# Mask by a 32-bit shift, a reordered first phase and 16 matmuls ahead of the scores

## What was changed

The mask tile becomes `drop`, in float32: 1.0 where a chunk is to be dropped and 0.0 where it is kept. VectorE shifts each pair of bf16 elements of E, read as one 32-bit integer, right by the bits of `drop` read as an integer. GpSimd's near tile is made from `drop` by a subtraction and a comparison. In the first phase TensorE does not wait for the constants; K's banks are doubled, the four V blocks of a quarter share one bank; half 0 of the second head's Q is projected in quarter 1, with its weights loaded there; the tables' load is issued after the third piece of X. The first 16 fed matmuls run ahead of the first scores, and the plan feeds three jobs in the first head instead of four, one job fewer being in the list.

```diff
@@ -54,14 +55,19 @@
 
 def _items(q):
 
-    return [("K", 0)] + [("Q", 0)] * (q % 2) + [("K", 1)] + [("V", x) for x in range(4)]
+    return [("K", 0)] + [("Q", 0)] * (q % 2) + [("K", 1)] + [("Q", 1)] * (q == 1) + [("V", x) for x in range(4)]
 
 
 ITEMS = [(q, kind, x) for q in range(4) for kind, x in _items(q)]
 NFIRST = len(ITEMS)
 
 FIRST_ROPES = [item for item in ITEMS if item[1] != "V"]
-FIRST_BANK = {("K", 0): 0, ("K", 1): 1, ("Q", 0): 2, ("V", 0): 4, ("V", 1): 5, ("V", 2): 6, ("V", 3): 7}
+
+
+def _first_bank(q, kind, x):
+
+    return {"K": 2 * x + q % 2, "Q": 7 if x or q == 3 else 4, "V": 5 + q % 2}[kind]
+
 
 
 def _jobs():
@@ -74,7 +80,7 @@
             jobs += [("V", g, q, 6 * g + 1) for q in range(4)]
         for x in range(4):
             if g or x:
-                jobs += [("Q", 4 * g + x, hf, 6 * g + 2 + x) for hf in range(2)]
+                jobs += [("Q", 4 * g + x, hf, 6 * g + 2 + x) for hf in range(2) if g or x > 1 or hf]
     return jobs
 
 
@@ -86,9 +92,9 @@
 RING = [b for b in range(4, NBLOCK) if b != 6]
 BLOCK_END = {b: j for j, (kind, g, x, b) in enumerate(JOBS)}
 Q_READY = {g: ROPES[j + 1] for j, (kind, g, x, b) in enumerate(JOBS) if kind == "Q" and x == 1}
-Q_READY[0] = len(FIRST_ROPES)
-
-PER_HEAD = [4, 3, 3, 3] + [4] * (NH - 4)
+Q_READY[0] = FIRST_ROPES.index((3, "Q", 0)) + 1
+
+PER_HEAD = [3, 3, 3, 3] + [4] * (NH - 4)
 
 
 
@@ -108,11 +114,14 @@
 FEED_SHARE = {7: 5.0, 0: 1.7, 6: 4.2, 1: 2.5, 5: 3.8, 2: 2.9, 4: 3.4, 3: 3.3}
 
 
+AHEAD = 16
+
+
 def _plan():
 
     feed, ends, rots = [], {}, {}
-    j, m = 0, 0
-    target = 0.0
+    j, m = 0, AHEAD
+    target = AHEAD / 32
     total = sum(FEED_SHARE.values())
     tail = False
     for n in range(NSTEP + 4):
@@ -344,27 +353,30 @@
         for k in range(8):
             te.wait_ge(s[f"xk_in{8 * q + k}"], 16)
             for kind, x in _items(q):
-                bank = t.ps[FIRST_BANK[kind, x]]
-                w = {("K", 0): t.wb[0], ("K", 1): t.wk1, ("Q", 0): t.wq0}.get((kind, x), t.wb[1])
-                sem = {("K", 0): "w_in0", ("K", 1): "w_in3", ("Q", 0): "w_in2"}.get((kind, x), "w_in1")
+                bank = t.ps[_first_bank(q, kind, x)]
+                w = {("K", 0): t.wb[0], ("K", 1): t.wk1, ("Q", 0): t.wq0,
+                     ("Q", 1): (t.wq1a, t.wq1b)[k // 4]}.get((kind, x), t.wb[1])
+                sem = {("K", 0): "w_in0", ("K", 1): "w_in3", ("Q", 0): "w_in2", ("Q", 1): "w_in4"}.get((kind, x), "w_in1")
                 if k % 4 == 0 and x < 2 and q < 2:
                     te.wait_ge(s[sem + "ab"[k // 4]], 16)
-                if k == 0 and kind == "V" and q > 0:
-                    te.wait_ge(s["v0_ev"], 4 * (q - 1) + x + 1)
-                if k == 0 and kind == "K" and q > 0:
-                    te.wait_ge(s["rope_ok"], FIRST_ROPES.index((q - 1, kind, x)) + 1)
+                if k == 0 and kind == "V" and x == 0 and q > 1:
+                    te.wait_ge(s["v0_ev"], q - 1)
+                if k == 0 and kind == "K" and q > 1:
+                    te.wait_ge(s["rope_ok"], FIRST_ROPES.index((q - 2, kind, x)) + 1)
                 if k == 0 and kind == "Q" and q > 1:
-                    te.wait_ge(s["rope_ok"], FIRST_ROPES.index((q - 2, kind, x)) + 1)
+                    te.wait_ge(s["rope_ok"], FIRST_ROPES.index((q - 2, "Q", 1)) + 1)
                 for ch in range(4 * k, 4 * k + 4):
                     if kind == "V":
-                        ins = te.matmul(bank[:, 0:128], t.X[:, q, ch, x * 128:(x + 1) * 128],
-                                        w[:, ch * 128:(ch + 1) * 128], start=(ch == 0), stop=(ch == 31))
+                        ins = te.matmul(bank[:, x * 128:(x + 1) * 128], t.X[:, q, ch, x * 128:(x + 1) * 128],
+                                        w[:, ch * 128:(ch + 1) * 128], start=(ch == 0 and x == 0), stop=(ch == 31),
+                                        skip_group_check=True)
                     elif kind == "K":
                         ins = te.matmul(bank[:], w[:, ch * 128:(ch + 1) * 128], t.X[:, q, ch, :],
                                         start=(ch == 0), stop=(ch == 31))
                     else:
 
-                        ins = te.matmul(bank[:], w[:, ch * 128:(ch + 1) * 128], _own(t, q // 2, ch),
+                        at = ch % 16 if x == 1 else ch
+                        ins = te.matmul(bank[:], w[:, at * 128:(at + 1) * 128], _own(t, q // 2, ch),
                                         start=(ch == 0), stop=(ch == 31))
                 if k == 7:
                     ins.then_inc(s["st_mm"], 1)
@@ -385,7 +395,7 @@
         for m in range(_count(kind)):
             ch = m % 32
             if x == 0 and m in (0, 16):
-                te.wait_ge(s[sem + "ab"[m // 16]], need)
+                te.wait_ge(s[f"w_in{place % 2}" + "ab"[m // 16]], 16 + 32 * (place // 2 + 1))
             if kind == "V":
                 ins = te.matmul(bank[:, (m // 32) * 128:(m // 32 + 1) * 128],
                                 t.X[:, x, ch, (m // 32) * 128:(m // 32 + 1) * 128], w[:, ch * 128:(ch + 1) * 128],
@@ -435,6 +445,8 @@
         last = a == len(_halves(i)) - 1
         if k >= 2:
             te.wait_ge(s["exp_ok"], k - 1)
+        if k == 1:
+            te.wait_ge(s["rope_ok"], len(FIRST_ROPES))
         for c in range(0, width, 512):
             wd = min(512, width - c)
             ins = te.matmul(ps[:, c:c + wd], q, kk[:, a * 1024 + c:a * 1024 + c + wd],
@@ -464,12 +476,14 @@
 
 
 def pe_program(te, t, s):
+    pe_start(te, t, s)
     te.wait_ge(s["const"], 16 * CONST_DMAS)
+    te.wait_ge(s["v0_ev"], 4)
     te.wait_ge(s["ones"], 1)
-    pe_start(te, t, s)
-    te.wait_ge(s["v0_ev"], 16)
     feed = pe_projection(te, t, s)
     part = pe_partial(te, t, s)
+    for m in range(AHEAD):
+        next(feed)
     for n in range(NSTEP + 4):
         if n < NSTEP:
             pe_scores(te, t, s, n)
@@ -645,8 +659,8 @@
     if i:
         if MASKED[n]:
             v.wait_ge(s["wm_ok"], MASKED[n])
-        v.scalar_tensor_tensor(t.M01[:, 0:nch], t.Cm[:, 0:nch], t.t8[:, 7:8], t.initb[:, 0:nch],
-                               ALU.is_ge, ALU.max).then_inc(s["m01_ok"], 1)
+        v.scalar_tensor_tensor(t.drop[:, 0:nch], t.Cm[:, 0:nch], t.t8[:, 7:8], t.initb[:, 0:nch],
+                               ALU.is_lt, ALU.mult).then_inc(s["drop_ok"], 1)
 
 
 def dve_inverse(v, t, s, n):
@@ -658,21 +672,21 @@
 
 def dve_mask(v, t, s, n):
     i = _unit(n)
-    v.wait_ge(s["m01_ok"], MASKED[n + 1])
+    v.wait_ge(s["drop_ok"], MASKED[n + 1])
     for kt0, nt in _mids(i):
         v.wait_ge(s["exp_ok"], HALF[n] + 1 if kt0 + nt <= 8 else HALF[n + 1])
         e = t.E[(HALF[n] + kt0 // 8) % 4]
-        part = e[:, 0:nt * 128].rearrange("p (c k) -> p c k", k=16)
-        v.tensor_tensor(part, part, t.M01[:, kt0 * 8:(kt0 + nt) * 8].to_broadcast([128, nt * 8, 16]),
-                        ALU.mult).then_inc(s["p_ok"], 1)
+        pairs = e[:, 0:nt * 128].bitcast(I32).rearrange("p (c k) -> p c k", k=8)
+        v.tensor_tensor(pairs, pairs, t.drop[:, kt0 * 8:(kt0 + nt) * 8].bitcast(I32).to_broadcast([128, nt * 8, 8]),
+                        ALU.logical_shift_right).then_inc(s["p_ok"], 1)
 
 
 def dve_program(v, t, s):
     v.memset(t.V[0][:, :, 128:129], 1.0).then_inc(s["ones"], 1)
     v.wait_ge(s["const"], 16 * CONST_DMAS)
     for r, (q, kind, x) in enumerate(FIRST_ROPES):
-        dve_rope(v, t, s, r, kind, x if kind == "K" else 0, q if kind == "K" else q // 2,
-                 t.ps[FIRST_BANK[kind, x]], True)
+        dve_rope(v, t, s, r, kind, x, q if kind == "K" else q // 2,
+                 t.ps[_first_bank(q, kind, x)], True)
     for n in range(NSTEP + 4):
         if n < NSTEP:
             dve_choose(v, t, s, n)
@@ -828,11 +842,13 @@
 
 def act_program(sc, t, s):
     for k, (q, kind, x) in enumerate(ITEMS):
-        sc.wait_ge(s["st_mm"], k + 1)
-        if kind == "V":
-            sc.copy(t.V[0][:, 4 * q + x, 0:128], t.ps[FIRST_BANK[kind, x]][:, 0:128]).then_inc(s["v0_ev"], 1)
-        else:
-            act_half(sc, t, s, FIRST_ROPES.index((q, kind, x)), t.ps[FIRST_BANK[kind, x]])
+        if kind == "V" and x == 3:
+            sc.wait_ge(s["st_mm"], k + 1)
+            sc.copy(t.V[0][:, 4 * q:4 * q + 4, 0:128],
+                    t.ps[_first_bank(q, kind, x)][:].rearrange("p (b c) -> p b c", c=128)).then_inc(s["v0_ev"], 1)
+        if kind != "V":
+            sc.wait_ge(s["st_mm"], k + 1)
+            act_half(sc, t, s, FIRST_ROPES.index((q, kind, x)), t.ps[_first_bank(q, kind, x)])
     for n in range(NSTEP + 4):
         for j in _jobs_at(JOB_END, n, 0, "KVQ"):
             act_projected(sc, t, s, j)
@@ -962,13 +978,13 @@
 def pool_near(gp, t, s, n):
 
     i = _unit(n)
-    gp.wait_ge(s["m01_ok"], MASKED[n + 1])
+    gp.wait_ge(s["drop_ok"], MASKED[n + 1])
     if MASKED[n]:
         gp.wait_ge(s["n_ok"], MASKED[n])
     gp.tensor_tensor(t.wm[:].rearrange("p (c k) -> p c k", k=16), t.trib[:].rearrange("p (c k) -> p c k", k=16),
```

(21 more changed lines are left out.)

## The program it belongs to

```python
q, k, v = x @ wq.T, x @ wk.T, x @ wv.T            # 32 query heads, 8 key/value heads of 128
q, k = rope(q), rope(k)
scores = q @ k.T / sqrt(128)                      # causal
chunk_max = masked_scores.reshape(..., S // 16, 16).max(-1)
topk_idx = top_k(chunk_max, 8)                    # 8 best chunks of 16 keys for each query
allowed = causal & (tok_mask(topk_idx) | k_pos < 128 | k_pos > q_pos - 128)
x = layernorm(x + softmax(where(allowed, scores, NEG)) @ v @ wo.T)
x = layernorm(x + gated_low_rank_experts(x))      # top 16 of 64 gates, rank 16
```

## Where the time went without the edit

| what | before |
|---|---|
| median of 3 runs | 2145.44 us (2139.12 to 2151.86) |
| the profiled execution: time | 2136.39 us |
| its span on the slowest core | 2134.9 us |
| TensorE (PE) busy | 1923.8 us, 90% |
| VectorE (DVE) busy | 1167.9 us, 55% |
| ScalarE (ACT) busy | 713.7 us, 33% |
| GpSimd (POOL) busy | 679.1 us, 32% |
| mask multiply on VectorE, 320 times | 302.2 us |
| mean granted clock, slowest core | 0.960 |

### One profiled run, no edit

One profiled execution on the slowest core, in us unless ns is written; L12 is line 12 of the kernel. 1 busy time (PEld: TensorE's weight loads), 2 busy tenths in 40 slices (PEclk: granted clock), 3 DMA queues, 4 the chain that ended last, 5 costly groups with the idle time before them and its releaser, 6 DMA issues.

```text
span 2134.9 us, 42105 instructions; the slowest of 8 cores (2103.5 to 2134.9 us)
## 1 busy us (share of the span) xinstructions
PE 1923.8 (90%) x14040; PEld 1097.8 (51%) x14272; DVE 1167.9 (55%) x2269; ACT 713.7 (33%) x1016; POOL 679.1 (32%) x1089
## 2 busy tenths in 40 slices
PE   3888889999999999999999995969999999888995
PEld 2454655755755755755855853524444444444442
DVE  0116778777777778777777787620000004553484
ACT  0113444444444444444444343310000003344452
POOL 4004445545445446455355453221111100000000
PEclk9899999999999999999999996989999999989998
DMA  9987969879789889699798798879999977961463
GB/s 166 170 137 88 119 109 130 129 119 130 116 114 131 116 110 131 122 128 129 117 130 123 112 133 171 183 158 139 136 137 133 138 118 226 305 239 41 186 242 124
DMA packets 424037, 303.37 MB, mean 142 GB/s; under 512 B 377104, under 2 KB 384272, under 8 KB 413072
## 3 DMA queue, kind: packets, MB, share of 16 engines
q0 software_dynamic: 39920, 134.76, 42.7%
q1 hardware_dynamic: 383904, 165.90, 39.5%
HBM read 297.96 MB, written 53.48 MB: 165 GB/s over the span
## 4 chain that ended last, share of the span: by engine, by line
PE 65%; DMA 13%; DVE 9%; issue 6%; ACT 4%; SPq 2%; POOL 1%; DVEq 0%; another core or an unknown queue 0%; ACTq 0%; POOLq 0%
PE pb L500 16%; PE pp L399 12%; PE pp L390 6%; PE pp L394 6%; PE pb L562 5%; PE ph L540 4%; PE po L461 4%; DMA PT<-E 4%; PE pS L440 4%; DVE Cm L636 3%; DMA wb<-wall 3%; PE ps L363 2%; ACT E L816 2%; PE pp L417 2%; DMA X<-xk 2%
## 5 line engine op out<-in xcount | busy, mean ns | idle before, releaser
L816 ACT ACTIVATE E<-pS,ngm 128x1024 bf16<-128x1024 f32 (+3 forms) x384 | 335.1, 899 | 606.0 <-DVE ngm L644 541.0
L399 PE MATMUL pp<-X,wb 128*128 128x512 bf16 x1920 | 459.7, 382 | 15.4 <-DMA wb<-wall 13.3
L666 DVE TENSOR_TENSOR E<-E,M 128x1024 bf16<-128x1024 bf16 (+1 forms) x320 | 302.2, 968 | 168.9 <-ACT E L816 168.8
L636 DVE TENSOR_REDUCE Cm<-pS 128x64 f32<-128x1024 f32 (+3 forms) x384 | 353.9, 949 | 47.3 <-PE pS L443 33.8
L500 PE MATMUL pb<-wo,OTr 128*128 128x512 bf16 x1537 | 340.7, 381 | 20.5 <-DMA wo<-wop 15.0
L399 PEld LDWEIGHTS pp<-X,wb 128*128 128x128 bf16 x1920 | 177.7, 98 | 196.3 <-issue 26.5
L500 PEld LDWEIGHTS pb<-wo,OTr 128*128 128x128 bf16 x1568 | 154.0, 98 | 206.9 <-issue 26.6
L390 PE MATMUL pp<-wb,X 128*128 128x128 bf16 x3584 | 222.4, 221 | 2.7 <-DVE K L628 2.3
L390 PEld LDWEIGHTS pp<-wb,X 128*128 128x128 bf16 x3584 | 208.2, 99 | 6.3 <-issue 4.5
L461 PE MATMUL po<-V,PT 128*128 128x129 bf16 x2304 | 181.8, 224 | 27.2 <-DMA PT<-E 19.5
L699 DVE CAST z<-pb 128x512 bf16<-128x512 f32 x24 | 14.9, 684 | 331.5 <-PE pb L500 331.5
(11 more groups left out here) (110 smaller groups left out, 1942.5 us busy)
## 6 DMA issues: line engine op xcount, KB each, us to landing
wb<-wall POOLq DMA_DIRECT2D x172, 256.0 KB, 5.5
wo<-wop POOLq DMA_DIRECT2D x32, 1024.0 KB, 30.0
X<-xk POOLq DMA_DIRECT2D x32, 512.0 KB, 77.4
xz<-xo SPq DMA_DIRECT2D x8, 2048.0 KB, 15.1
x1scr<-xz SPq DMA_DIRECT2D x6, 2048.0 KB, 13.3
abscr<-ap POOLq DMA_DIRECT2D x32, 256.0 KB, 36.3
abscr<-bp POOLq DMA_DIRECT2D x32, 256.0 KB, 32.7
A<-abscr POOLq DMA_DIRECT2D x8, 1024.0 KB, 16.2
```

Of the source, the lines that this page charges most:

```text
L399: ins = te.matmul(bank[:], wq[:, at * 128:(at + 1) * 128], _own(t, x, ch), start=(ch == 0), stop=(ch == 31))
L636: v.tensor_reduce(t.Cm[:, a * 64:a * 64 + width // 16], t.pS[(HALF[n] + a) % 2][:, 0:width].rearrange("p (c k) -> p c k", k=16), AX.X, ALU ...
L666: v.tensor_tensor(part, part, t.M01[:, kt0 * 8:(kt0 + nt) * 8].to_broadcast([128, nt * 8, 16]), ALU.mult).then_inc(s["p_ok"], 1)
L816: sc.activation(t.E[k % 4][:, 0:width], t.pS[k % 2][:, 0:width], AF.Exp, bias=t.ngm[n % 2][:, 0:1], scale=SCALE).then_inc(s["exp_ok"], 1)
```

## On the chip

New time over old: 1.048, so slower.

The changed kernel takes 2254.38 us (median), against 2148.65 us for the kernel before, run beside it: a ratio of 1.048, 95% interval 1.039 to 1.057. It is slower, and far outside the range that was forecast.

The account below looks back on a forecast made before the run. TensorE was taken to set the time nearly everywhere, about 90% busy. Gains of 6 us from the first phase, 4 us from waits for PT and 4 us where only attention is left sum to 14 us: 2131 us, range 2117 to 2146.

Parts of the forecast that it names:

- Where TensorE sets the time: Where the change acts: TensorE sets the time nearly everywhere, about 90% busy, and seldom waits in the fed part of attention.
- The 16 matmuls, counted as 5 us gained at the start: Ahead of the first scores: the 16 matmuls fill 5 us of TensorE's gap, part of 6 us net gained.
- The gap ahead of the first scores, 5.9 us, "most of it filled": Between first phase and first scores: most of TensorE's 5.9 us is filled by the 16 matmuls, 5 us.
- The wait for ring weights, forecast to grow by 6 us from 4.6: Start of attention: first ring weights wanted about 7 us earlier, so the 4.6 us wait grows by some 6 us.
- The first phase ends near 154 us with half a Q more done: First phase: ends near 154 us as before, with 7 us of work, half the second head's Q, already done.
- The mask: Attention: a 1024 piece costs 695 ns instead of 1226, some 130 us off VectorE, hardly any on the path while fed.
- The 8 us that it was to bring: Mask's gain: 4 us from waits for PT while matmuls are fed, 4 us where only attention is left.
- The other side: Slower case: shift no faster than multiply, 15 us more for ring weights, lower clock after; 2151 us; chance of slower 0.05.

## Review

### Why the prediction was wrong

The forecast was 2131 us, faster by 14 us; measured were 2254.38 us, slower by 4.8%. The main cause is the start of the plan's target at half a job. It shifts every later projection job by half a job against the pairs of attention steps, for the whole of attention. With that one number put back to 0.0 and all the rest of the change kept, the kernel took 2127.07 us; with only the 16 matmuls and that half job added to the kernel before, it took 2240.83 us.

- *Where TensorE sets the time.* The prediction said that TensorE sets it nearly everywhere and waits seldom where it is fed. True of the kernel before, but it took this for a property of the load, when it was one of the order. Projections waited 3.8 us for the rotation of K and Q between 300 and 1250 us before, and 60.0 us after, with VectorE 117 us less busy over the span. The share of VectorE did not save the time; the place of the rotation in the step cost it.
- *The 16 matmuls, counted as 5 us gained at the start.* This is the step that failed. Their effect was sought only in the gap that they fill; the half job that goes with them in the plan was put at nothing, without a reason. It cost 127 us in the changed kernel. On the slowest cores the waits are 74 us longer between 300 and 1250 us than with the target put back (87.8 against 14.0), 35 us longer from 1250 to 1600 us (84.2 against 48.8), and 20.6 us longer for the ring weights at the start: 130 of the 137 us between the two spans (2252.2 and 2114.9). (The windows are the same in time; the changed kernel is further behind in its work at the end of each, and 9.3 us of the last 84.2 are still waits for the rotation.) Of the 74 us, 59 are waits for the rotation (60.0 against 0.7), which stands behind the chunk maxima of the step in which the bank is wanted (six times, 7.4 us in all, GpSimd's near tile held VectorE up as well). The wait for ScalarE's output grew by 25 us (26.2 against 1.2), and that for ring weights fell by 9. Each of the waits for ScalarE's output stands behind an exponential that waited for a DMA transpose of E; SyncE issues those in order, and it waited 100.8 us for the transposes of the heads' outputs, against 50.8 us with the target put back. When the rotation was placed one step earlier and the half job kept, the waits for the rotation went to 0.0, but the kernel still took 2201.16 us: the wait for ScalarE's output was 39.1 us there, and the 20.8 us for ring weights stayed.
- *The gap ahead of the first scores, 5.9 us, "most of it filled".* Only 2 us of it went: in the changed kernel TensorE waits 3.9 us for ScalarE's copy of V before it may start the 16 matmuls.
- *The wait for ring weights, forecast to grow by 6 us from 4.6.* It grew by 16 us, to 20.6. The direction was right, the size too small: the plan wants the first ring block in the first step, and the second half of it again two steps later. With the target at 0.0 it was 0.0 on the slowest core and at most 3.3 us on the others.
- *The first phase ends near 154 us with half a Q more done.* Right: it ended at 154.6 us, against 154.3. The wait of 26.0 us for the tables was exchanged for one for X, 30.2 us in all instead of 7.1.
- *The mask.* The price was right: 690 ns measured, 695 expected, 127 us off VectorE. The 8 us that it was to bring were too few: alone it brought 16 us by the medians (ratio 0.992, 0.988 to 0.995). Its ratio and that of the change with the target put back (0.989, 0.985 to 0.993) overlap, so the worth of the first phase and of the 16 matmuls by themselves can't be told from nothing.
- *The other side.* The strongest way to a slower kernel was given as a slow shift and 15 us more for ring weights, 2151 us. The ring weights did take 16 us more, but the shift was fast, and the way that came about was not among those weighed.

Two things are open: why the transpose of a head's output lands later in a shifted plan, and why the stretch without fed projections got so long on some cores: 84.2 us of waits between 1250 and 1600 us on the slowest, 43.2 on the best, in one run. By the plan it has ten steps instead of nine. A single wait of 14.8 to 18.8 us for PT or ScalarE's output stood on four cores of the changed kernel; with only the 16 matmuls and the half job added to the kernel before it was 12.6 to 19.5 us on all eight, and with only the mask changed 14.7 us on one core. The longest was 4.8 us in the kernel before and 8.8 us with the target put back. So the half job has a part in it, but is not needed for it. In this wait of the changed kernel the transposes of E, the loads of the output weights and those of the transposed heads are under way together, at a DMA share of 1.34 (the time of the packets, as a share of that of the core's 16 DMA engines). The Trainium skill, "Trainium Kernel Development and Optimization", "Key Constraints", says that DMAs from the queues of SP and POOL run on the same 16 engines and interleave; the high share is in line with that, but no run here took one of the loads away.

### What to carry to other kernels

A plan that deals work out by a running target has a phase, and a constant added at its start moves every later item, not the first ones. When such a constant changes, list for the steady state, step by step, where each buffer is freed and where it is wanted again, on the engines that free it; do this before pricing what the change does at its own place. Work pulled ahead should be charged to the first steps only, so that the items fall on their old places afterwards.

### What the runs showed that was not expected

Half a job, 16 of 32 matmuls, cost 4.2% on the kernel before, though no engine had more to do: the busy time of VectorE was 1171.7 us against 1167.9. The two places of the rotation that were tried in the shifted plan were both bad, at 2254 and 2201 us. And a mask that took VectorE's busy time down by 117 to 119 us brought 16 us: TensorE's waits fell by some 8 us between 300 and 1250 us, from 25.8 to 17.3 in the mean of the cores, and by 7 us between 130 and 300 us, from 19.8 to 13.0.
